# Shared expert with its bias in PSUM and quarters in turn; row statistics inside the first attention's steps

## The chip, the cores and the metric

One core of one Trainium2 chip runs the whole program in one launch. The metric is device microseconds of that core. The engines are TensorE (PE in the rows, PEld its weight loads), VectorE (DVE), ScalarE (ACT), GpSimd (POOL) and SyncE (SP). Each works through its own instructions in order and waits for the others by semaphores. TensorE's clock has two levels here, 1.2 and 2.4 GHz; the profile shows the granted share of the higher one.

## What is computed

Two layers on x (32 batches of 128 rows, 128 wide). In the kernel a batch is a tile, and four tiles are a group (8 groups).

```python
x = x + xattn0(layernorm(x), ctx)    # 16 heads, rope, softmax
x = x + ffn0(layernorm(x))           # the stage that changes
x = x + xattn1(layernorm(x), ctx)
x = x + ffn1(layernorm(x))

# ffn0, per row of h = layernorm(x)
var = mean(h * h)
n = h * rsqrt(var + 1e-8) * norm_weight
shared = relu(n @ sw1 + sb1) @ sw2 + sb2        # 128 -> 512 -> 128
probs = sigmoid(n @ router_w.T)                 # 8 experts, the two highest
w = scores / (sum(scores) + 1e-6)
routed = sum over the two: w_e * (relu(n @ ew1[e] + eb1[e]) @ ew2[e] + eb2[e])
out = shared + routed
```

## The kernel before

**Stages.** `build` runs consts, `attention(0)`, `ffn0`, `attention(1)`; the second feed-forward is part of the last. Between blocks all engines meet at a barrier. By the profile attention 0 ends at 213 us, the shared expert at about 366, the routed blocks at about 605.

**Attention 0** is one hand-written order of steps t, one tile b = t entering per step, with later pieces of tiles t-1 to t-4 beside it. In a step VectorE does: pieces for a later group, `add_x(t-4)` (residual addition of the tile that leaves, line 574), `maxima(t,0)` and `maxima(t,1)` (568), `normalise(t-3)` (579, 582), `maxima(t,2)` and `maxima(t,3)`. TensorE makes the scores whose maxima are taken in four units of two products, `p1` (682), in two banks: units 2 and 3 wait until the maxima of units 0 and 1 have been read. Step t's unit 3 waits for `negmax` 4b+2, that is, for `maxima(t,1)`.

**ffn0, the row statistics.** The layer norm and the RMS norm after it need one mean and one scale per row. VectorE's `statistics(g)` (1095, 1099) makes BN_STATS and BN_AGGR of the four tiles of a group, GpSimd's `scales(g)` (938, 941) the factor, VectorE's `norm(g)` (1107) the normalised rows. TensorE transposes them (`transposes`, 1323), ScalarE's `copy_xT` (1005, 1008) takes them to SBUF and makes the high part, GpSimd's `x_low` (946) the low part. `logits` (1336) feed the router. `split_weights(n)` (ScalarE 1013, VectorE 1114) splits expert n's two weight matrices, one expert per group, beside the shared expert.

**ffn0, the shared expert.** Products are exact: three matmuls of high and low parts (`exact`, 1344), each with 512 columns. A group has four quarters hb of the hidden width. `up(g)` makes all four, each in its own PSUM bank (0 to 3); ScalarE's `relu` (1019) adds the bias and writes `hid`, ScalarE's `high` (1025) its high part, VectorE's `lows` (1238) the low part; `down(g)` makes the result, `copy_out` (1030) adds the second bias, `transpose_out` (1368) turns it back and `accumulate` (1243) adds it to x. TensorE's order is: up(0), up(1), prefix(0), then for each g: logits, down(g), transpose_out(g-1), transposes(4+g), up(g+2).

**ffn0, the router.** For each half of the tiles (h = 0 and 1) VectorE runs `route` (1137 to 1160) on the probabilities, TensorE `prefix` (1376, 1377), VectorE `places` (1181 to 1222), which ends in the slots of each row, and `block_experts` (1226 to 1232). Then GpSimd scatters the 16 tiles of the half to DRAM, two indirect DMAs a tile (`scatter`, 953), in the first half with `scales` and `x_low` of groups 4 to 7 in between, in the second without anything in between.

**ffn0, the routed blocks.** 78 blocks of 128 rows, a software pipeline on TensorE (`block_transpose` 1417, `block_up` 1427 to 1432, `hidden_transpose` 1439, `block_down` 1450 to 1456) with ScalarE (1073, 1081, 1088) and VectorE (1298, 1305, 1312). Its first transpose waits for all eight `accumulate`s. The blocks of the second half wait for the second half's scatters. When the first half's 39 blocks are stored, GpSimd gathers their results by 32 indirect DMAs in a row (994).

## Time and profile before

| | us |
|---|---|
| median of 3 runs (890.45 to 896.68) | 893.9 |
| the profiled execution | 899.99 |
| its span, first to last instruction | 898.3 |
| TensorE busy, share of the span | 729.0, 81% |
| VectorE busy | 546.2, 61% |
| ScalarE busy | 513.7, 57% |
| GpSimd busy | 316.2, 35% |

A row of the timeline gives start, duration, engine and line, operation, output and inputs, the number of instructions that it merges, and in brackets the idle time of the engine before it with what ended it. "issue" is a wait that the profile doesn't name, "remote" a release from a source that it doesn't know. Ends of matmuls are modelled, so a late release is seen at the waiting engine. The profiled execution is 6.1 us above the median.

### The profile page before, as it was taken

The numbers are of one execution on the slowest core, as the hardware profiler recorded it, in microseconds if no ns is written. First come the engines' busy times: TensorE is split into PE (matmuls) and PEld (weight loads), VectorE is DVE, ScalarE is ACT, GpSimd is POOL, SyncE is SP. The second block draws the span as 40 slices with busy tenths as digits, with TensorE's granted clock in tenths as the row PEclk, the third lists the DMA queues.
The fourth block names the chain that finished last, engine by engine and source line by source line (L and its number), as shares of the span: only waits on it lengthen the run. The fifth ranks groups of instructions, "written<-read, shape, count | busy, mean of one in ns | idle before, by whom it ended". The sixth has DMA issues, their size and how long they took to land. (4 is left out here: it accounts for less than half of the span.)

```text
span 898.3 us, 19540 instructions
## 1 busy us (share of the span) xinstructions
PE 729.0 (81%) x6654; PEld 537.9 (60%) x6654; DVE 546.2 (61%) x1395; ACT 513.7 (57%) x824; POOL 316.2 (35%) x495
## 2 busy tenths in 40 slices
PE   6889999994757762799995199978388899998997
PEld 5556666663636541588884088876255566665553
DVE  6788887774645770355551056647477898776573
ACT  4468888883535750355551055545167778886343
POOL 5755544214388457000007600003555632212110
PEclk8999999997659985799997589999769999999699
DMA  6696554611012231012122212116945555600001
GB/s 199 99 147 144 112 103 105 127 31 49 24 61 82 70 94 53 18 53 67 45 58 58 71 33 64 34 33 156 144 110 88 97 76 73 87 10 2 12 36 47
DMA packets 72370, 66.77 MB, mean 74 GB/s; under 512 B 8115, under 2 KB 63317, under 8 KB 72021
## 3 DMA queue, kind: packets, MB, share of 16 engines
q1 hardware_dynamic: 57764, 51.88, 28.4%
q0 software_dynamic: 4096, 8.40, 3.4%
q10 hardware_dynamic: 10416, 5.25, 2.2%
q8 instruction: 58, 0.95, 0.5%
q14 instruction: 36, 0.29, 0.1%
HBM read 21.55 MB, written 16.65 MB: 43 GB/s over the span
## 5 line engine op out<-in xcount | busy, mean ns | idle before, releaser
L568 DVE TENSOR_REDUCE a_negmax<-psum 128x4 f32<-128x512 f32 x256 | 164.4, 684 | 4.4 <-PE psum L682 3.7
L438 ACT ACTIVATE temp<-psum 128x1024 f32<-128x1024 f32 x128 | 131.0, 1024 | 23.0 <-PE psum L693 12.5
L1305 DVE TENSOR_TENSOR f_h_lo<-psum,f_h_hi 128x512 fp32r<-128x512 f32 x78 | 53.9, 691 | 101.0 <-ACT f_h_hi L1088 96.2
L682 PE MATMUL psum<-a_k_stack,a_q_stack 96*128 96x256 bf16 x512 | 82.1, 279 | 6.7 <-DVE a_negmax L568 2.7
L707 PE MATMUL psum<-temp,a_v_st 128*18 128x128 f32 x2048 | 81.6, 277 | 5.1 <-ACT a_q_stack L453 1.1
L953 POOL DMA_INDIRECT xs<-scratch,slots x64 | 66.7, 1043 | 49.3 <-DVE slots L1222 31.2
L693 PE MATMUL psum<-a_q_stack,a_k_stack 128*128 128x128 bf16 x1024 | 80.1, 222 | 3.7 <-issue 1.3
L1081 ACT ACTIVATE f_hid<-psum 128x512 f32<-128x512 f32 x78 | 46.6, 597 | 55.5 <-PE psum L1432 44.8
L693 PEld LDWEIGHTS psum<-a_q_stack,a_k_stack 128*128 128x128 bf16 x1024 | 61.6, 99 | 27.5 <-issue 27.3
L373 POOL CAST a_nm_cols<-a_negmax 128x16 bf16<-128x16 f32 x64 | 13.5, 212 | 177.9 <-DVE a_negmax L568 177.5
L707 PEld LDWEIGHTS psum<-temp,a_v_st 128*18 128x18 f32 x2048 | 46.8, 97 | 46.8 <-issue 39.6
L660 PE MATMUL psum<-scratch,attn_w 128*128 128x512 f32 x96 | 55.0, 656 | 18.1 <-DVE a_rest_k L561 10.4
L453 ACT ACTIVATE a_q_stack<-psum 32x1024 bf16<-32x1024 bf16 x64 | 65.0, 1016 | 2.8 <-PE psum L715 1.3
L1073 ACT ACTIVATE f_x_hi<-psum,f_nw 128x128 fp32r<-128x128 f32 x78 | 28.6, 368 | 63.4 <-PE psum L1417 45.1
L1450 PE MATMUL psum<-f_w,f_h_hi 128*128 x312 | 57.0, 306 | 4.3 <-ACT f_h_hi L1088 2.5
L1429 PE MATMUL psum<-f_w,f_x_hi 128*128 x78 | 46.6, 598 | 16.9 <-issue 16.9
L1439 PE MATMUL psum<-ident,f_hid 128*128 128x128 f32 x312 | 48.5, 280 | 10.3 <-issue 10.3
L682 PEld LDWEIGHTS psum<-a_k_stack,a_q_stack 96*128 96x128 bf16 x512 | 43.9, 99 | 20.5 <-DVE a_negmax L568 7.0
L994 POOL DMA_INDIRECT f_x_hi<-ys,slots x16 | 15.1, 945 | 116.3 <-DVE f_hid L1312 111.8
L1439 PEld LDWEIGHTS psum<-ident,f_hid 128*128 128x128 f32 x312 | 39.9, 145 | 21.9 <-issue 11.8
L1456 PE MATMUL psum<-f_w,f_h_lo 128*128 x312 | 51.1, 287 | 0.0
L1088 ACT ACTIVATE f_h_hi<-psum 128x512 fp32r<-128x512 f32 x78 | 46.2, 593 | 6.3 <-PE psum L1439 3.3
(231 smaller groups left out, 1688.1 us busy)
## 6 DMA issues: line engine op xcount, KB each, us to landing
a_k_stack<-a_k_parts SPq DMA_DIRECT2D x192, 64.0 KB
a_q_stack<-a_q_parts SPq DMA_DIRECT2D x96, 128.0 KB
xs<-zeros ACTq DMA_DIRECT2D x8, 640.0 KB, 5.1
f_w_in<-in_f_w SPq DMA_DIRECT2D x18, 256.0 KB
scratch<-xs SPq DMA_DIRECT2D x18, 256.0 KB, 3.4
ys<-f_hid SPq DMA_DIRECT2D x18, 256.0 KB, 2.4
scratch<-in_ctx SPq DMA_DIRECT2D x16, 256.0 KB, 5.8
x<-in_x SPq DMA_DIRECT2D x8, 256.0 KB, 5.9
```

The lines of the kernel that those rows point to most:

```text
L438: nc.scalar.activation(pt[:, unit].rearrange("p a b t -> p (a b t)"), ps[:, P2_BANK:P2_BANK + 2].rearrange("p a n -> p (a n)"), ACT.Exp, s ...
L453: nc.scalar.activation(rows, nm_psum[STACK_ROWS:P].unsqueeze(1).to_broadcast([MAX_ROWS, BLK, P]), ACT.Copy).then_inc(s["nm_out"], 1)
L568: nc.vector.tensor_reduce(negmax[:, b % 2, :, 2 * unit:2 * unit + 2].rearrange("p n b -> p b n"), ps[:, P1_BANK + unit % 2].rearrange("p ( ...
L660: nc.tensor.matmul(ps[:, A_BANK], weights[w][swapped], (self.xT, self.cT)[w][:, g % 2], start=True, stop=True).then_inc(s["mm_" + qk[w]], 1)
L682: last = nc.tensor.matmul(ps[:, P1_BANK + unit % 2, 2 * j * P:2 * (j + 1) * P], q_cols(b, blk, STACK_ROWS), k_cols(b, blk, STACK_ROWS, sli ...
L693: last = nc.tensor.matmul(ps[:, P2_BANK + par, bass.ts(j, P)], k_cols(b, blk, P, par), q_cols(b, blk, P), start=True, stop=True)
L707: last = nc.tensor.matmul(ps[32 * j:32 * j + V_COLS, PV_BANK, bass.ts(half, P)], v_st[:, b % 2, c0:c0 + V_COLS], pt[:, half, par, j], star ...
L953: pool.indirect_dma_start(self.xs[:], bass.IndirectOffsetOnAxis(self.slots[:, b, n:n + 1], 0), xn[:, b], None,).then_inc(self.scattered[h] ...
L1305: nc.vector.tensor_tensor(h_lo[:, n % 2], ps[:, H_BANKS[n % 2]], h_hi[:, n % 2], ALU.subtract,).then_inc(s["bh_lo"], 1)
L1439: last = nc.tensor.transpose(ps[:, H_BANKS[k % 2], bass.ts(hb, P)], hid[:, k % 2, bass.ts(hb, P)], self.ident[:])
L1450: nc.tensor.matmul(bank[:, 0:2 * P], h_hi[:, k % 2, bass.ts(hb, P)], w[:, e, c:c + 2 * P], start=hb == 0, stop=False)
L1456: last = nc.tensor.matmul(bank[:, 0:P], h_lo[:, k % 2, bass.ts(hb, P)], w[:, e, c:c + P], start=False, stop=hb == HB - 1)
```

## The change

- **Row statistics.** In attention 0, VectorE makes BN_STATS and BN_AGGR of the tile that was added in the step before, right behind `add_x` and ahead of `maxima(t,0)`; the last tile's come after the last step. `statistics` of ffn0 and its waits are gone.
- **Bias.** The shared bias is split into three bf16 rows (`s_rows`, by three small DMAs of SyncE ahead of expert 2's load) and multiplied with ones into each bank as the first of four matmuls. ScalarE's `relu` and the tile `hid` are gone from this part: `high` reads PSUM with ReLU, VectorE's `low` takes maximum with zero and subtracts in one operation on PSUM. VectorE's `split_biases` moves from behind group 0 to the very start.
- **Quarters.** TensorE goes up(0), prefix(0), then for each g and quarter: down(g,hb), up(g+1,hb), with transpose_out(g-1) behind quarter 0 and transposes(4+g), logits(3+g) and prefix(1) behind quarter 1. `up` now waits for `h_lo` of the same quarter of the group before. ScalarE and VectorE follow, with the two weight splits of a group apart and `norm(4+g)` behind low(g+1,1) and the first split. `block_experts(0)` moves from ahead of the first lows to behind group 0.
- **GpSimd.** The memsets of `b1_rows` and `b2_rows` move behind the low parts of group 3, `scales(4)` ahead of the first scatter; the others come one group earlier, `x_low` two tiles earlier.

```diff
+                    def row_statistics(b):
+                        dve.wait_ge(s["x_add"], b + 1)
+                        nc.vector.bn_stats(self.row_bn[:, b % 2], self.x[:, b]).then_inc(s["row_stats"], 1)
+                        dve.wait_ge(s["row_stats"], b + 1)
+                        nc.vector.bn_aggr(self.row_mv[:, b], self.row_bn[:, b % 2]).then_inc(s["row_mv"], 1)
...
                         if 0 <= t - 4 < B:
                             add_x(t - 4)
+                        if l == 0 and 0 <= t - 5 < B:
+                            row_statistics(t - 5)
                         if 0 <= t < B:
                             maxima(t, 0)
                             maxima(t, 1)
...
+                    if l == 0:
+                        row_statistics(B - 1)
...
                     for n, e in enumerate(order):
+                        if n == 2:
+                            sp.wait_ge(s["b_low"], 1)
+                            for part in range(3):
+                                sp.dma_start(s_rows[part:part + 1], b_parts[E0 * HB:NE * HB, part]).then_inc(s["s_rows"], 16)
...
-                    nc.gpsimd.memset(b1_rows[:], 0.0).then_inc(s["rows_zero"], 1)
-                    nc.gpsimd.memset(b2_rows[:], 0.0).then_inc(s["rows_zero"], 1)
...
                         x_low(g)
-
+                    nc.gpsimd.memset(b1_rows[:], 0.0).then_inc(s["rows_zero"], 1)
+                    nc.gpsimd.memset(b2_rows[:], 0.0).then_inc(s["rows_zero"], 1)
+
+                    scales(G // 2)
...
-                        g = G // 2 + (b - 2) // 3
+                        g = G // 2 + 1 + (b - 2) // 3
                         if (b - 2) % 3 == 0 and b >= 2 and g < G:
                             scales(g)
-                        g = G // 2 + (b - 6) // 3
-                        if (b - 6) % 3 == 0 and b >= 6 and g < G:
+                        g = G // 2 + (b - 4) // 3
+                        if (b - 4) % 3 == 0 and b >= 4 and g < G:
                             x_low(g)
...
+                    def high(g, hb):
                         act.wait_ge(s["up"], HB * g + hb + 1)
-                        wait(act, s["h_lo"], HB * (g - 1) + hb + 1)
-                        nc.scalar.activation(hid[:, hb], ps[:, UP_BANK + hb], ACT.Relu,
-                                             bias=b1[:, HB * SH + hb:HB * SH + hb + 1]).then_inc(s["relu"], 1)
...
-                        nc.scalar.activation(h_hi[:, hb], hid[:, hb], ACT.Copy).then_inc(s["h_hi"], 1)
+                        nc.scalar.activation(h_hi[:, hb], ps[:, UP_BANK + hb], ACT.Relu).then_inc(s["h_hi"], 1)
...
+                    for hb in range(HB):
+                        high(0, hb)
                     for g in range(G):
...
+                        if g + 1 < G:
+                            high(g + 1, 0)
+                        split_weights(g + 1, 0)
+                        if g + 1 < G:
+                            high(g + 1, 1)
+                            high(g + 1, 2)
+                        copy_out(g)
+                        if g + 1 < G:
+                            high(g + 1, 3)
+                        split_weights(g + 1, 1)
                         if g < G // 2:
                             copy_xT(G // 2 + g)
...
+                    def low(g, hb):
+                        dve.wait_ge(s["h_hi"], HB * g + hb + 1)
+                        wait(dve, s["down"], HB * (g - 1) + hb + 1)
+                        nc.vector.scalar_tensor_tensor(h_lo[:, hb], ps[:, UP_BANK + hb], 0.0, h_hi[:, hb].bitcast(F32),
+                                                       ALU.max, ALU.subtract).then_inc(s["h_lo"], 1)
...
-                    statistics(0)
-                    statistics(1)
+                    split_biases()
                     for g in range(G // 2):
                         norm(g)
...
                     places(0)
-                    block_experts(0)
+                    for hb in range(HB):
+                        low(0, hb)
                     for g in range(G):
-                        lows(g)
-                        split_weights(g + 1)
+                        if g + 1 < G:
+                            low(g + 1, 0)
+                            low(g + 1, 1)
+                        split_weights(g + 1, 0)
                         if g < G // 2:
-                            if g < 3:
-                                statistics(5 + g)
                             norm(4 + g)
+                        if g + 1 < G:
+                            low(g + 1, 2)
+                            low(g + 1, 3)
+                        split_weights(g + 1, 1)
+                        if g > 0:
+                            accumulate(g - 1)
                         if g == 0:
-                            split_biases()
+                            block_experts(0)
...
+                    ones = ones16[0:3].unsqueeze(1).to_broadcast([3, GB, P])
...
+                        wait(pe, s["h_lo"], HB * (g - 1) + hb + 1)
+                        bank = ps[:, UP_BANK + hb]
+                        nc.tensor.matmul(bank, s_rows[:, bass.ts(hb, P)], ones, start=True, stop=False)
+                        exact(bank, ws_hi[:, 0, bass.ts(hb, P)], ws_lo[:, 0, bass.ts(hb, P)],
+                              x_hi[:, g], x_lo[:, g], False, True).then_inc(s["up"], 1)
...
-                    up(0)
-                    up(1)
+                    for hb in range(HB):
+                        up(0, hb)
                     prefix(0)
                     pe.wait_ge(s["xT"], G // 2)
                     for g in range(G):
...
+                        for hb in range(HB):
+                            down(g, hb)
+                            if g + 1 < G:
+                                up(g + 1, hb)
+                            if hb == 0 and g > 0:
+                                transpose_out(g - 1)
+                            if hb == 1 and g < G // 2:
+                                transposes(G // 2 + g)
+                            if hb == 1 and 0 < g <= G // 2:
+                                logits(G // 2 + g - 1)
+                            if hb == 1 and g == 5:
+                                prefix(1)
```

## Rows read from the trace of the kernel before

**Rows 1.** Busy by stretch: us; PE, PEld, DVE, ACT, POOL; PEclk, DMA, GB/s.

```profile
180.00:200.00 20.00, 19.37 (x282) 12.89 (x280) 15.06 (x35) 17.30 (x23) 2.62 (x12) 1.00 0.12 35
262.00:366.00 104.00, 59.85 (x236) 45.95 (x234) 49.72 (x116) 49.05 (x87) 64.97 (x67) 0.76 0.21 70
```

**Rows 2.** Timeline of VectorE and TensorE in attention 0, steps 5 and 31.

```profile
68.39 1.29 DVE L568 TENSOR_REDUCE a_negmax<-psum 128x4 f32<-128x512 f32 x2
...
197.44 0.29 DVE L574 TENSOR_TENSOR x<-psum,x 128x128 f32<-128x128 f32 x1 [1.19 <-PE psum L719]
197.66 1.29 DVE L568 TENSOR_REDUCE a_negmax<-psum 128x4 f32<-128x512 f32 x2
...
198.78 0.62 PE L682 MATMUL psum<-a_k_stack,a_q_stack 96*128 96x256 bf16 x4
```

**Rows 3.** Timeline of VectorE in attention 0: statistics of a tile and what follows.

```profile
23.60 0.28 DVE L527 BATCH_NORM_STATS2 a_bn<-x 128x6 f32<-128x128 f32 x1
...
24.03 0.60 DVE L538 TENSOR_SCALAR scratch<-x,a_mv,a_rstd 128x128 f32<-128x128 f32 x2
```

**Rows 4.** Timeline of ScalarE, VectorE and TensorE at the shared expert's entry.

```profile
217.18 0.27 ACT L1035 ACTIVATE f_b_src<-psum 36x128 f32<-36x128 f32 x1 [5.09 <-PE psum L1381]
...
219.95 1.12 DVE L1107 TENSOR_SCALAR scratch<-x,f_mv,f_scale 128x128 f32<-128x128 f32 x4 [4.07 <-POOL f_scale L941]
...
233.69 0.77 PE L1344 MATMUL psum<-f_x_hi,f_ws_hi 128*128 128x512 f32 x1
...
260.94 0.21 DVE L1120 CAST f_b_parts<-f_b_src 45x128 bf16<-45x128 f32 x1
...
261.75 0.28 DVE L1126 TENSOR_TENSOR f_b_parts<-f_b_rest,f_b_parts 45x128 bf16<-45x128 f32 x1
```

**Rows 5.** Timeline of VectorE and TensorE, group 0, and VectorE's part of a group.

```profile
242.36 0.42 DVE L1181 TENSOR_TENSOR_SCAN attn_w<-psum,zero 128x128 f32<-128x128 f32 x1 [3.04 <-PE psum L1377]
...
248.13 0.77 PE L1344 MATMUL psum<-f_h_hi,f_ws_hi 128*128 128x512 f32 x1 [5.81 <-DVE f_h_lo L1238]
...
284.78 0.68 DVE L1243 TENSOR_TENSOR x<-psum,x 128x512 f32<-128x512 f32 x1
...
294.68 1.28 DVE L1114 TENSOR_TENSOR f_w<-f_w_in,f_w 128x512 fp32r<-128x512 f32 x2
295.89 1.10 DVE L1107 TENSOR_SCALAR scratch<-x,f_mv,f_scale 128x128 f32<-128x128 f32 x4
296.91 0.68 DVE L1243 TENSOR_TENSOR x<-psum,x 128x512 f32<-128x512 f32 x1
```

**Rows 6.** Timeline of all engines at the end of the shared expert.

```profile
320.57 0.98 POOL L953 DMA_INDIRECT xs<-scratch,slots  x1 [17.31 <-DVE slots L1222]
...
335.45 0.69 DVE L1243 TENSOR_TENSOR x<-psum,x 128x512 f32<-128x512 f32 x1 [0.72 <-remote]
...
341.55 0.84 PE L1368 MATMUL psum<-ident,temp 128*128 128x128 f32 x4
...
360.00 0.69 DVE L1243 TENSOR_TENSOR x<-psum,x 128x512 f32<-128x512 f32 x1 [23.86 <-remote]
...
366.55 0.66 PE L1417 MATMUL psum<-ident,scratch 128*128 128x128 f32 x2 [4.63 <-DVE x L1243]
```

**Rows 7.** Timeline of VectorE in the routed blocks before and beside the gathers.

```profile
471.77 0.41 DVE L1312 TENSOR_REDUCE f_hid<-psum 128x128 f32<-128x256 f32 x1
...
474.25 0.41 DVE L1312 TENSOR_REDUCE f_hid<-psum 128x128 f32<-128x256 f32 x1
...
500.79 0.42 DVE L1312 TENSOR_REDUCE f_hid<-psum 128x128 f32<-128x256 f32 x1 [14.76 <-remote]
...
518.84 0.41 DVE L1312 TENSOR_REDUCE f_hid<-psum 128x128 f32<-128x256 f32 x1
```

**Rows 8.** The scatters' line and the gathers' (every second): min/median/max ns, first and last start.

```profile
L953 POOL DMA_INDIRECT xs<-scratch,slots x64: 954/958/4797, 247.3 to 359.9; - x64
...
L994 POOL DMA_INDIRECT f_x_lo<-ys,slots x16: 940/944/957, 473.9 to 511.4; - x16
```

More of the change, by code:

```diff
@@ L141, in build @@
             self.zero = self.sb("zero", [P, 1])
+            self.row_bn = self.sb("row_bn", [P, 2, 6])
+            self.row_mv = self.sb("row_mv", [P, B, 2])
             self.iota8 = self.sb("iota8", [P, 8])
@@ L1232, in block_experts @@
                         nc.vector.tensor_copy(block_of[:, HSLOT * h:HSLOT * (h + 1)], blockf[:]).then_inc(s["block_of"], 1)
-                    def lows(g):
-                        for hb in range(HB):
-                            dve.wait_ge(s["h_hi"], HB * g + hb + 1)
-                            wait(dve, s["down"], HB * (g - 1) + hb + 1)
-                            nc.vector.tensor_tensor(h_lo[:, hb], hid[:, hb], h_hi[:, hb], ALU.subtract,
-                                                    ).then_inc(s["h_lo"], 1)
+                    def low(g, hb):
[3 more added lines that the diff above has]
+                                                       ALU.max, ALU.subtract).then_inc(s["h_lo"], 1)
                     def accumulate(g):
```

94 lines of the change are left out of this document (25 added, 69 removed).

## Prediction

> **What bounds the kernel now.** I read four views, in this order. First, busy time by stretch [rows 1]: late in attention 0 TensorE is busy 19.37 of 20 us, so whatever makes TensorE wait there lengthens it. The shared expert is bound by no engine: from 262 to 366 TensorE, VectorE and ScalarE are busy 60, 50 and 49 of 104 us, and the granted clock averages 0.76, so it moves between 1.2 and 2.4 GHz. Second, the timeline inside attention steps [rows 2, 3], to see how long after VectorE's maxima TensorE uses the banks. Third, the timeline of the shared expert [rows 4, 5], to see which wait ends last in each group. Fourth, what happens beside GpSimd's long runs of indirect DMAs [rows 6 to 8]. There TensorE's results are released very late: the four transposes at 341.55 take 0.84 us, yet VectorE's addition that needs them idles 23.86 us and starts at 360.00, when the last scatter is issued (359.9). The routed blocks show the same beside the gathers (the second issued at 473.9, the last at 511.4): one block in 2.48 us before them (471.77 to 474.25), then only three more up to 518.84. I call this a slow stretch; its cause the profile doesn't say.
>
> **Attention 0: row statistics.** Each tile's two operations now stand between the residual addition (L574) and the first two maxima (L568). Two starts show their price on VectorE: from 23.60 to 24.03, 0.43 us [rows 3]. They don't fall into a gap: VectorE idles before L574 (1.19 us at 197.44, released by TensorE), not behind it. TensorE's second L682 group of a step reuses the two banks that these maxima free. In step 31 the maxima end at 197.66 + 1.29 = 198.95; the four products of that group start at 198.78, their second pair some 0.2 us later (four in 0.62), just when it may [rows 2]. Read like this, 23 of the steps 5 to 31 are as tight, the first at 68.39, the last at 197.66, with 0.06 to 0.17 us; in steps 7, 11, 15 and 19 transposes or products for a later group lie between, and there is room for the 0.43. So 23 x 0.43, less what slack there is (0.03 a step beyond the release's own 0.06), is 9.2; I take +9. Behind the waiting product is all of TensorE's step, which has next to no idle time to give back. Bounds: 0 if TensorE makes it up, 27 x 0.43 = 11.6 if no step has slack. A gain is excluded, as nothing is taken out. The last tile's statistics add 0.4 after the last step.
>
> **Entry of the shared expert.** Removed: VectorE's statistics before and between the norms, and GpSimd's two big memsets ahead of the scales. The first norm starts at 219.95, after 4.07 us of waiting for a scale [rows 4]. Now the scales come earlier, but VectorE first splits the biases, which waits for ScalarE's bias copy (217.18 + 0.27) and takes 1.1 us (260.94 to 262.03): 217.5 + 1.1 + 0.4 = 219.0. So that norm gains only 0.9 us; what is late next is the copy and the DMA before it. The later norms follow without statistics between them, and TensorE's chain of transposes and logits becomes the limit: I put the first up product at 231, not 233.69. The memsets move behind the low parts, ahead of the slots: hidden under the routing, and if that cover were gone they would put off the first scatter, and through it only the later groups' low parts. SyncE's three added DMAs stand ahead of expert 2's load, whose own wait ends later; TensorE needs them at 231, when they are long in.
>
> **Group 0.** Before, 24 up products stand ahead of the prefix, now 12 and 4 bias products: 16 of 512 columns at 1.2 GHz, 0.43 each, 6.8 us. The prefix's result comes at 238, not 242.3; the places and slots follow it, 4.4 earlier. The low parts now follow without the block table ahead: down(0) at 242.6 instead of 248.13 [rows 5].
>
> **Groups 1 to 7.** A group took 12.1 us (addition to addition, 284.78 to 296.91) [rows 5]. Now TensorE has 24 + 4 products (28 x 0.21 = 6.0 at 2.4 GHz), 8 transposes 0.9, logits 1.0: 7.9 us. But groups 0 to 3 keep a serial wait: the transposes of group 4+g stand right behind up(g+1,1), and the norm they need comes behind low(g+1,1) and a weight split. From the end of up: ScalarE's pass and its release 0.8, low 0.7 (0.69 is VectorE's time for 128x512 from PSUM at 360.00), split 0.6 (half of the pair at 294.68), norm 1.1 (295.89), release 0.1: 3.3 us. That makes 11.2, and with some low clock (rows of before average 0.76) 13. So the alternation gives little: group 0 (28 x 0.43 + 3.3 from 242.6) ends near 258, group 3 at 292 to 297, group 4, without a norm, at 300 to 306; I take 303. Behind it come low, split and addition 2.9, routing 3.9 (the prefix waits for it), lows, splits and addition 6.3, places 4.0: slots and scatters from 320.5 (317 to 324), as before (320.57) [rows 6]. Then table and gates 1.9, the last lows, down(7), copy, transposes and addition 6.1: the shared expert ends at 328.5, not at 366.
>
> **What that end is worth.** The 32 scatters (one in 1.27 us, from 320.57 to 359.9 in the rows) end at 361 as before. Releases were late after them to 366.55, and after the gathers to about 518 [rows 6 to 8]. The routed blocks now fall into this: slowness began by 335.45, where a first addition is released late, 15 us into the scatters at most, and within 28 us of the first gather. So blocks begun at 328.5, 8 us into the scatters, get at most one through ahead of it (by the scatters' own case two or three, which is inside the range) and, as beside the gathers, three in it: four by 366, worth 4 x 2.48 = 9.9 us. I take -10. Bounds: 0, if none gets through, and 366.5 - 328.5 = -38, if nothing is slow. I take the near end because both long unbroken runs show it; the first run of scatters, which doesn't, is broken by other GpSimd work.
> The Trainium skill (SBUF — State Buffer, "Who interferes with whom") says that DMA never contends with a compute engine, and that TensorE and ScalarE never wait on anyone. By that the blocks would run at their full rate under the scatters, and the sum would be that of the first rival. This trace doesn't agree where TensorE's releases lie beside indirect DMAs: VectorE idles 14.76 us before 500.79.
> ScalarE loses the ReLU pass and gains no time by it, as it isn't last in a group.
>
> **Sum** against the profiled execution (898.3 span, 899.99 in all, 6.1 above the median of 893.9): +9 - 10 = -1. What entry and groups gain lies inside the -10. Median: 893.
>
> **The rivals.** Forecast, chance 0.54: attention +9, stage -10, 893; its own range 884 to 903 (cost 5 to 12, gain 4 to 15).
> No slow stretch in the blocks, 0.20: -38 + 9 = -29, 865. For: beside the first scatters TensorE works at its usual rate. Against: [rows 7].
> Statistics hidden, 0.10: TensorE makes up the 0.43 elsewhere in the step: -10, 884. Against: its 19.37 of 20 us.
> Slower, 0.16: the 3.3 us wait in each group keeps the clock at 1.2 GHz. Then groups 1 to 3 take 28 x 0.43 + 3.3 = 15.3 and more, group 4 13.5: it ends at 317.5, the scatters start at 335 and end at 375.5, the slow stretch at 380.5, less four blocks 370.6: +4 against 366.5, with +9 it is +13, 907. It decides once a group takes over 14.5 us. For: the average of 0.76. Against: it was reached with more idle time.
>
> **How the numbers follow.** A measurement of this kernel can't tell about 1% from no change: 885 to 902.8. Forecast: 0.46 within, 0.04 on each side. No slow stretch: faster. Statistics hidden: half and half. Faster 0.04 + 0.20 + 0.05 = 0.29; same 0.46 + 0.05 = 0.51; slower 0.04 + 0.16 = 0.20. The range reaches from 862, in the fast rival, to 903, and leaves out mostly the slow one.
>
> **What would show it.** Tight attention steps become 0.4 us longer, with VectorE's maxima as TensorE's releaser. Relative to attention's end, the first up product comes 3 us and down(0) 5.5 us earlier. In groups 0 to 3 TensorE idles 3.3 us for a norm. The last addition comes 8 us after the second scatters start, and then about four blocks, not fourteen, pass beside them. The forecast is wrong if blocks run at 2.48 us there, if the first scatters turn slow too, or if attention's steps keep their length.

## The result, and the profile after

| | before | after |
|---|---|---|
| median, us | 894.6 (10 runs) | 918.15 (10 runs) |
| lowest to highest | 890.45 to 901.12 | 910.79 to 926.45 |
| ratio, 95% interval | | 1.0258 (1.022 to 1.0295) |
| span of the profiled execution | 898.3 | 916.4 |

The change makes the kernel 2.6% slower. The forecast was 893, within 862 to 903; the rival that ended slower had 907. Some executions take 1 to 2% longer at a lower granted clock; the ratios leave these out, the medians don't.

The stages first: busy time by stretch, in the columns of [rows 1]. The third row is the whole stage from the last row statistics to the last accumulation.

```profile
180.00:200.00 20.00, 18.75 (x269) 12.24 (x272) 15.64 (x41) 16.51 (x22) 2.64 (x12) 1.00 0.17 49
266.00:361.00 95.00, 74.25 (x264) 45.57 (x262) 45.14 (x101) 32.79 (x57) 40.98 (x41) 0.82 0.20 65
218.70:361.00 142.30, 105.59 (x358) 66.47 (x358) 66.55 (x164) 45.67 (x79) 69.69 (x78) 0.73 0.19 59
```

In attention 0, TensorE is busy 18.75 of 20 us where it was 19.37. The timeline of one late step, VectorE and TensorE's score products, answers to [rows 2]:

```profile
197.57 0.29 DVE L576 TENSOR_TENSOR x<-psum,x 128x128 f32<-128x128 f32 x1 [1.01 <-PE psum L731]
197.78 0.28 DVE L581 BATCH_NORM_STATS2 row_bn<-x 128x6 f32<-128x128 f32 x1
198.09 0.18 DVE L583 BATCH_NORM_AGGREGATE row_mv<-row_bn 128x2 f32<-128x6 f32 x1
198.19 1.27 DVE L570 TENSOR_REDUCE a_negmax<-psum 128x4 f32<-128x512 f32 x2
...
198.92 0.39 PE L694 MATMUL psum<-a_k_stack,a_q_stack 96*128 96x256 bf16 x2
199.52 0.39 PE L694 MATMUL psum<-a_k_stack,a_q_stack 96*128 96x256 bf16 x2 [0.20 <-DVE a_negmax L570]
199.84 0.63 PE L719 MATMUL psum<-temp,a_v_st 128*18 128x128 f32 x16
...
202.78 1.27 DVE L570 TENSOR_REDUCE a_negmax<-psum 128x4 f32<-128x512 f32 x2
```

The mechanism is the one foretold: the maxima start later, and the second pair of products waits for them. But from these maxima to those of the next step it is 4.59 us, against 4.39 before: the price is 0.20, not 0.43. Before, four products ran from 198.78 and the values' products (now L719) came at 199.49, 0.71 behind; now it is 0.92. So the later pair took up part of a gap that TensorE already had behind it.

The middle of the shared expert, the timeline of TensorE from the wait for the norm of group 5 on, answers to the group of [rows 5]:

```profile
275.23 1.11 PE L1322 MATMUL psum<-ident,scratch 128*128 128x128 f32 x4 [3.04 <-DVE scratch L1107]
...
281.24 0.63 PE L1343 MATMUL psum<-f_h_hi,f_ws_hi 128*128 128x512 f32 x1
281.67 0.63 PE L1343 MATMUL psum<-f_h_hi,f_ws_lo 128*128 128x512 f32 x1
...
284.29 0.40 PE L1343 MATMUL psum<-f_h_hi,f_ws_hi 128*128 128x512 f32 x1
284.53 0.40 PE L1343 MATMUL psum<-f_h_hi,f_ws_lo 128*128 128x512 f32 x1
284.76 0.39 PE L1343 MATMUL psum<-f_h_lo,f_ws_hi 128*128 128x512 f32 x1
285.08 0.38 PE L1356 MATMUL psum<-f_ones,f_s_rows 3*128 3x512 bf16 x1
285.39 0.50 PE L1343 MATMUL psum<-f_x_hi,f_ws_hi 128*128 128x512 f32 x1
...
287.16 0.63 PE L1372 MATMUL psum<-ident,temp 128*128 128x128 f32 x4 [0.80 <-DVE x L1241]
...
292.75 0.66 PE L1322 MATMUL psum<-ident,scratch 128*128 128x128 f32 x4 [3.04 <-DVE scratch L1107]
```

L1356 is the bias product, three bf16 rows by ones; L1343 are the exact products. Read the distances between starts, not the durations. The wait is 3.04 us, as forecast (3.3). Behind it two products are 0.43 apart (281.24 to 281.67: 1.2 GHz), and only from about 284 on 0.23 to 0.24 (2.4 GHz). Around a bias product it is 0.32 and 0.31, and the product behind that comes 0.34 later. And there is a third wait that I hadn't seen, 0.80 us for the accumulation L1241. From wait to wait the group took 17.5 us. VectorE's accumulations give the groups' pace and the end (the same timeline):

```profile
286.33 0.68 DVE L1241 TENSOR_TENSOR x<-psum,x 128x512 f32<-128x512 f32 x1
...
302.98 0.68 DVE L1241 TENSOR_TENSOR x<-psum,x 128x512 f32<-128x512 f32 x1
...
320.50 0.69 DVE L1241 TENSOR_TENSOR x<-psum,x 128x512 f32<-128x512 f32 x1
...
330.47 0.68 DVE L1241 TENSOR_TENSOR x<-psum,x 128x512 f32<-128x512 f32 x1
...
360.31 0.69 DVE L1241 TENSOR_TENSOR x<-psum,x 128x512 f32<-128x512 f32 x1 [1.27 <-PE psum L1372]
```

16.7 and 17.5 us with a norm, 10.0 without. So the second half's slots come late, and with them the scatters. GpSimd, VectorE and one row of ScalarE in what follows answer to [rows 6]:

```profile
346.80 0.96 POOL L966 DMA_INDIRECT xs<-scratch,slots  x1 [19.49 <-DVE slots L1221]
...
372.71 0.35 DVE L1297 SCALAR_TENSOR_TENSOR f_x_lo<-psum,f_nw,f_x_hi 128x128 fp32r<-128x128 f32 x1 [1.91 <-issue]
...
386.69 0.96 POOL L966 DMA_INDIRECT xs<-scratch,slots  x1 [0.30 <-issue]
...
390.51 0.60 ACT L1098 ACTIVATE f_h_hi<-psum 128x512 fp32r<-128x512 f32 x1 [9.20 <-remote]
...
391.14 0.69 DVE L1304 TENSOR_TENSOR f_h_lo<-psum,f_h_hi 128x512 fp32r<-128x512 f32 x1 [18.08 <-ACT f_h_hi L1098]
392.02 0.42 DVE L1311 TENSOR_REDUCE f_hid<-psum 128x128 f32<-128x256 f32 x1 [0.19 <-remote]
```

The last scatter is issued at 386.69, and VectorE stands still for 18.08 us up to 391.14. It waits for ScalarE's h_hi, and that one reads what TensorE wrote and had waited 9.20 us, with `remote` as releaser again. The fourth block's x_lo, VectorE's first piece of a block (372.71), shows how far the blocks got ahead of it: four had entered the pipeline, and none came out, for the first output addition is at 392.02. From about 403 on they run at 2.47 us. Where the 18.1 us are, by starts in both traces:

| | before | after | difference |
|---|---|---|---|
| last residual addition of attention 0 | 212.82 | 217.59 | +4.8 |
| first exact up product | 233.69 | 238.52 | +4.8 |
| first second-half scatter | 320.57 | 346.80 | +26.2 |
| last accumulation of the shared expert | 365.61 | 360.31 | -5.3 |
| output addition (L1311) of the eighth routed block | 392.63 | 410.10 | +17.5 |
| first gather | 472.65 | 489.89 | +17.2 |
| span | 898.3 | 916.4 | +18.1 |

So the shared expert ends 5.3 us earlier, and the routed blocks are 17.5 us later. The scatters decide: they end 26.8 us later (359.9 to 386.7), and the blocks follow them 9.3 us more closely, as their pipeline is already filled.

The 5.3 us are no gain of the new order. In the kernel before, the last two accumulations themselves lie in the slow stretch (VectorE idles 23.86 us before 360.00 [rows 6]). The experiments with breaks show both ends without it.

### The profile page after: what moved, and what is told of

The parts are those of the page before. It is cut to its first block and busy times, and to the rows that moved or that the text cites. A ratio compares the mean times of both kernels' runs of the same rounds, so it can differ in the third digit from the quotient of the medians.

```text
span 916.4 us, 19619 instructions
## 1 busy us (share of the span) xinstructions
PE 750.1 (82%) x6686; PEld 535.4 (58%) x6686; DVE 545.1 (59%) x1395; ACT 496.4 (54%) x792; POOL 311.7 (34%) x495
## 3 DMA queue, kind: packets, MB, share of 16 engines
HBM read 21.55 MB, written 16.65 MB: 42 GB/s over the span
## 5 line engine op out<-in xcount | busy, mean ns | idle before, releaser
L570 DVE TENSOR_REDUCE a_negmax<-psum 128x4 f32<-128x512 f32 x256 | 163.7, 682 | 5.5 <-PE psum L694 4.9
L694 PE MATMUL psum<-a_k_stack,a_q_stack 96*128 96x256 bf16 x512 | 86.0, 280 | 13.7 <-DVE a_negmax L570 10.5
L719 PE MATMUL psum<-temp,a_v_st 128*18 128x128 f32 x2048 | 81.7, 277 | 4.6 <-ACT temp L440 2.2
L966 POOL DMA_INDIRECT xs<-scratch,slots x64 | 62.8, 981 | 45.6 <-DVE slots L1221 27.8
L705 PEld LDWEIGHTS psum<-a_q_stack,a_k_stack 128*128 128x128 bf16 x1024 | 60.7, 98 | 26.8 <-issue 26.5
L719 PEld LDWEIGHTS psum<-temp,a_v_st 128*18 128x18 f32 x2048 | 46.0, 97 | 45.3 <-issue 37.0
L1444 PE MATMUL psum<-ident,f_hid 128*128 128x128 f32 x312 | 48.9, 281 | 17.2 <-issue 17.2
L1034 ACT ACTIVATE f_h_hi<-psum 128x512 fp32r<-128x512 f32 x32 | 19.1, 596 | 72.4 <-PE psum L1343 72.4
L1098 ACT ACTIVATE f_h_hi<-psum 128x512 fp32r<-128x512 f32 x78 | 46.2, 592 | 18.1 <-remote 15.0
L1455 PEld LDWEIGHTS psum<-f_w,f_h_hi 128*128 128x128 f32 x312 | 43.7, 197 | 16.1 <-issue 16.1
```

The source lines that it names most:

```text
L570: nc.vector.tensor_reduce(negmax[:, b % 2, :, 2 * unit:2 * unit + 2].rearrange("p n b -> p b n"), ps[:, P1_BANK + unit % 2].rearrange("p ( ...
L694: last = nc.tensor.matmul(ps[:, P1_BANK + unit % 2, 2 * j * P:2 * (j + 1) * P], q_cols(b, blk, STACK_ROWS), k_cols(b, blk, STACK_ROWS, sli ...
L705: last = nc.tensor.matmul(ps[:, P2_BANK + par, bass.ts(j, P)], k_cols(b, blk, P, par), q_cols(b, blk, P), start=True, stop=True)
L719: last = nc.tensor.matmul(ps[32 * j:32 * j + V_COLS, PV_BANK, bass.ts(half, P)], v_st[:, b % 2, c0:c0 + V_COLS], pt[:, half, par, j], star ...
L966: pool.indirect_dma_start(self.xs[:], bass.IndirectOffsetOnAxis(self.slots[:, b, n:n + 1], 0), xn[:, b], None,).then_inc(self.scattered[h] ...
L1444: last = nc.tensor.transpose(ps[:, H_BANKS[k % 2], bass.ts(hb, P)], hid[:, k % 2, bass.ts(hb, P)], self.ident[:])
```

## The experiments

Four groups: what makes the groups long, what the statistics cost, what the slow stretch is, and all of it together. Ratios are to the kernel before, timed beside each; the medians of before lay between 893.9 and 898.8.

**The norm moved to the front of its group** (norm_first), on the changed kernel:

```diff
 for g in range(G):
+    if g < G // 2:
+        norm(4 + g)
     if g + 1 < G:
         low(g + 1, 0)
         low(g + 1, 1)
     split_weights(g + 1, 0)
-    if g < G // 2:
-        norm(4 + g)
```

> The changed kernel with one move: in groups 0 to 3 of the shared expert the norm of group 4+g comes ahead of low(g+1,0) on VectorE, not behind low(g+1,1) and a weight split. Theory (the wait for that norm, 3.04 us in each group, and the half clock in the 6 to 7 us behind it make the groups 14.4 to 17.5 us long, so the second scatters start late, and the slow stretch lies beside them): the 3.04 us waits go, groups take 11 to 13 us, slots of the second half come near 328 instead of 345.86, the last scatter near 370 instead of 388, and the time falls by about as much, 17 us: 901 (895 to 906). Rival A (the four bias products a group, with their changes between bf16 and fp32r, keep the groups long): groups stay over 14 us and the time falls by less than 5: over 913. Rival B (the slow stretch doesn't hang on the scatters): the slots come earlier, but the routed blocks get through no earlier and the time stays within 3 us of 918.

Measured: 901.4 us, 1.0062 (1.0028 to 1.0096), the time that the theory gave. In its timeline the accumulations are 10.4 us apart, less than the 11 to 13 expected, and GpSimd's second scatters start at 325.29:

```profile
288.58 0.68 DVE L1241 TENSOR_TENSOR x<-psum,x 128x512 f32<-128x512 f32 x1
...
298.99 0.68 DVE L1241 TENSOR_TENSOR x<-psum,x 128x512 f32<-128x512 f32 x1
...
325.29 0.95 POOL L966 DMA_INDIRECT xs<-scratch,slots  x1 [19.50 <-DVE slots L1221]
```

The stretch between these two accumulations, in the changed kernel and in norm_first, in the columns of [rows 1]:

```profile
286.33:302.98 16.65, 12.81 (x45) 7.67 (x44) 5.58 (x12) 5.21 (x10) 9.12 (x9) 0.79 0.17 56
288.58:298.99 10.41, 9.61 (x45) 6.09 (x44) 6.89 (x13) 5.22 (x10) 8.24 (x8) 1.00 0.30 94
```

16.65 less 10.41 is 6.24 us: the wait's 3.04, and 3.2 that the granted clock accounts for (0.79 against 1.00 of 16.65 us is 3.5). In the next group it is 17.52 less 10.41, 7.1 us. Taking away one wait gives back 17 of the change's 23.6 us. Both rivals fall as they were put; that the bias products cost much too is shown below.

**The wait filled with products** (fill). Ahead of those transposes TensorE runs eight fp32r products of 128x512, of no use, into the bank that they write next:

```diff
 if hb == 1 and g < G // 2:
+    fill(G // 2 + g)
     transposes(G // 2 + g)
```

> The changed kernel with eight products more in each of groups 0 to 3 (128x512 fp32r, into the bank that the transposes write next), put where TensorE waits 3.04 us for the norm of group 4+g; their results are overwritten and the output is the same. Theory (the half clock behind the wait costs more than the wait): TensorE stays at or near 2.4 GHz through the wait, the 6 to 7 us at half clock behind it become 3 to 4, each group is 2 to 3 us shorter, the second slots come 8 to 12 us earlier, and the time falls by about that: 906 to 911. Rival (the clock falls for another reason, or only the wait itself counts): the clock behind the wait stays at half, the groups keep their length or grow by 0.4 us (eight products at 1.2 GHz take 3.4 us, the wait 3.04), 917 to 921.

Measured: 914.8 us, 1.0181 (1.0109 to 1.0253). Against the changed kernel that is 3 us less by the medians and 7 by the ratios, where 7 to 12 were expected, and the interval is 6 us to each side: the times don't decide here. (The profiled execution had a span of 920.2, with 4.5 us more in the first two steps of attention 0; only the groups are read.) Its accumulations are 15.2, 13.7 and 10.0 us apart where they were 16.65, 17.5 and 10.0. Two waits of its timeline of TensorE, and the products behind them:

```profile
293.09 1.98 PE L1329 MATMUL psum<-f_x_hi,f_ws_hi 128*128 128x512 f32 x8
296.38 0.63 PE L1322 MATMUL psum<-ident,scratch 128*128 128x128 f32 x4 [1.31 <-issue]
...
298.41 0.63 PE L1350 MATMUL psum<-f_h_lo,f_ws_hi 128*128 128x512 f32 x1
...
308.33 2.02 PE L1329 MATMUL psum<-f_x_hi,f_ws_hi 128*128 128x512 f32 x8
311.60 0.63 PE L1322 MATMUL psum<-ident,scratch 128*128 128x128 f32 x4 [1.24 <-issue]
...
313.41 0.40 PE L1350 MATMUL psum<-f_h_lo,f_ws_hi 128*128 128x512 f32 x1
```

In the second case TensorE keeps 2.4 GHz right through (a product takes 0.40), and the group is 3.8 us shorter with the wait still there. In the first it falls to half clock all the same (0.63), though for less long. Of the four waits, two keep the full clock. So the clock's loss is separate from the wait's, and it can be had back by work of no use; but not reliably, and the wait itself stays.

**The bias products left out** (no_bias). The matmul of three bias rows by ones goes, and the output lacks the shared expert's first bias:

```diff
-nc.tensor.matmul(bank, s_rows[:, bass.ts(hb, P)], ones, start=True, stop=False)
 exact(bank, ws_hi[:, 0, bass.ts(hb, P)], ws_lo[:, 0, bass.ts(hb, P)],
-      x_hi[:, g], x_lo[:, g], False, True).then_inc(s["up"], 1)
+      x_hi[:, g], x_lo[:, g], True, True).then_inc(s["up"], 1)
```

> The changed kernel without the 32 bias products of the shared expert: the first layer's bias of the shared expert is left out, so this part of the computation is missing. Theory (a bias product costs more than its 0.21 us, because of what stands around it when TensorE goes between fp32r and bf16: about 0.4 us of the 2.1 a quarter takes at half clock, 1.6 to 2 us a group): the groups are 1.5 to 2.5 us shorter, seven of them bring the second slots 10 to 15 us earlier, and the time falls by about that: 903 to 909. Rival (the groups are set by the wait for the norm and by VectorE's and ScalarE's passes, and the bias products lie beside these): under 4 us, 914 to 919.

Measured: 902.4 us, 1.0111 (1.0054 to 1.0169), just below the expected 903 to 909. Two groups with a norm take 13.7 us instead of 16.65 and 17.5, at the same waits of 3.04. So taking a bias product out is worth 3.0 / 4 = 0.75 us and more there, where I had put 0.21. Not all of it is the product itself: between those two accumulations the granted clock averages 0.88 without the bias products and 0.79 with them, and that is some 1.9 of the 3.0 us (an estimate: 0.21 of 16.65 us less 0.12 of 13.67). In the group behind, with no wait for a norm and at full clock in both kernels, it is 9.97 against 8.38 us, 0.40 a product. By the starts it is a little more: a down and an up quarter take 284.63 to 286.55 = 1.92 us in the trace of norm_first at full clock; six products at 0.235 would be 1.41, so 0.5. Why the clock comes back sooner without them isn't shown.

One by one, this part and the norm's place give back 16 and 17 us, together more than the 23.6 that the change lost. So the two effects overlap, and no run takes out both.

**The statistics alone** (attention_only): the kernel before, with the row statistics in attention 0 and without those of the feed-forward stage.

> The kernel before with the row statistics alone: taken in the steps of attention 0, and taken out of the feed-forward stage; its shared expert is as before. Theory from the changed kernel's trace (attention 0 ends 4.8 us later, the first up product comes 1.3 us nearer to it, and the second scatters, not the groups, set the end of the stage): +2 to +5 us, 897 to 900. Rival (my prediction's size, 0.4 us in each of 23 steps): +9 less 3, 901 and more. Rival (the statistics taken off VectorE in the groups let the second scatters start earlier): 0 or less, 891 to 895.

Measured: 904.2 us, 1.0081 (1.0046 to 1.0116), that is +7.3, above the +2 to +5 of my theory. Its profile (of the longest of its ten executions) has steps of 5.45 and 4.60 us like the changed kernel's (5.22 and 4.39 before), 5.0 us over the attention; the first up product comes 21.6 us behind the last addition instead of 20.9. So the prediction's +9 - 3 was nearly right in time by luck, and not in its working: it is 5 in attention 0, and a loss and no gain of 3 at the entry. Some 1.5 more lie in attention 1, where steps 3 and 4, by the starts of their residual additions, take 6.10 and 6.57 us against 5.62 and 5.57, though nothing in its code differs. Of the thirteen profiled kernels with the row statistics, eleven have these two steps at 12.3 to 13.3 together; no_bias has 11.6 and wider_memset 11.1, like the three kernels without them (11.2). So this part can't be put down to the statistics, and no run tells what makes it.

**The statistics in the gap** (stats_in_gap):

```diff
+if l == 0 and 0 <= t - 5 < B:
+    row_statistics(t - 5)
 if 0 <= t - 4 < B:
     add_x(t - 4)
-if l == 0 and 0 <= t - 5 < B:
-    row_statistics(t - 5)
```

> The changed kernel with the row statistics of tile t-5 ahead of the residual addition of tile t-4 in each step of attention 0, not behind it; nothing else. Theory (the 0.43 us lengthens a step because it stands between that addition and the maxima; ahead of the addition VectorE idles some 1.2 us for TensorE): the steps go back from 5.45 and 4.59 to 5.22 and 4.39 us, attention 0 ends 4.5 to 5 us earlier, and the time is 913 (911 to 914.5), the later half of the last steps included. Rival (VectorE's whole work in a step sets its length, wherever the statistics stand): the steps stay at 5.45 and 4.59, 917 to 919.

Measured: 914.8 us, 1.0213 (1.0152 to 1.0275). VectorE in two steps of its timeline:

```profile
198.33 0.28 DVE L581 BATCH_NORM_STATS2 row_bn<-x 128x6 f32<-128x128 f32 x1
198.65 0.18 DVE L583 BATCH_NORM_AGGREGATE row_mv<-row_bn 128x2 f32<-128x6 f32 x1
199.61 0.29 DVE L576 TENSOR_TENSOR x<-psum,x 128x128 f32<-128x128 f32 x1 [0.78 <-PE psum L731]
...
204.00 0.29 DVE L576 TENSOR_TENSOR x<-psum,x 128x128 f32<-128x128 f32 x1 [0.77 <-PE psum L731]
```

4.39 us a step again. The same two operations cost nothing on the other side of the addition, where VectorE waits for TensorE anyway. From the first residual addition to the last it is 149.7 us, against 154.9 in the changed kernel and 149.9 before. The time agrees with both readings: its difference to the changed kernel is small against the width of its interval, and only the steps decide.

**Breaks between the indirect DMAs.** GpSimd does a power of 128x4 values, of no use, behind every fourth DMA: in the changed kernel's gathers alone (gathers_broken), and in both the second scatters and the gathers of the kernel before (before_broken).

```diff
+def pause():
+    breaks.append(nc.gpsimd.tensor_tensor(self.scrap[:, 4:8], self.scrap[:, 0:4], self.half[:, 0:GB],
+                                          ALU.pow).then_inc(s["scrap"], 1))
+    pool.wait_ge(s["scrap"], len(breaks) + 1)
...
 for b in range(HALF):
     for n in range(2):
         pool.indirect_dma_start(yg[n][:, b], None, self.ys[0:HBLK * P],
...
+    if b % 2 == 1:
+        pause()
```

> The changed kernel with a 1.04 us GpSimd operation (a power on 128x4 values of no use) behind every fourth gather of the routed half; the 32 second scatters are left as they are, as a control. In the changed kernel five blocks took from 491.50 to 541.62 beside the gathers, against 2.47 us each elsewhere, so 37.7 us are lost there. Theory 1 (an unbroken run of indirect DMAs is what makes TensorE's releases late, and other GpSimd work in between cures it, as in the first scatter run): the blocks keep 2.5 to 3 us each beside the gathers, and the time falls by 25 to 37: 881 to 893. Theory 2 (the number of indirect DMAs issued makes the lateness, breaks or not): the slow stretch becomes longer by eight operations, 10 us: 925 to 930. Theory 3 (what counts is that the blocks run under indirect DMAs at all): the same as theory 2 in time, but no block at 2.47 us from the first gather on.

> The kernel before, with the 1.04 us GpSimd operation behind every fourth indirect DMA, in the second scatters and in the gathers. Theory 1 (unbroken runs make TensorE's releases late; the breaks cure it in both places): the additions of groups 6 and 7 come near 336 to 342 instead of 360 and 365.61, the first blocks with them, which is worth 18 to 24 us, and the gathers' stretch gives 27 as in the changed kernel: 843 to 855. Theory 2 (only gathers, which write SBUF, profit): 27 us, 865 to 870. Theory 3 (the slow stretch of the scatters follows the scatters' own end, which the breaks put off by 10 us): 870 to 880.

Measured: gathers_broken 891.2 us, 0.9943 (0.9907 to 0.9979), 27 below the changed kernel; before_broken 849.1 us, 0.9491 (0.9441 to 0.9541), 45 below the kernel before. By the times theory 1 holds in both places. The other theories fall: the number of DMAs is the same, GpSimd's run is longer, and the time is far shorter. The cure isn't complete: eight blocks beside the gathers still take 3.4 to 5.3 us in gathers_broken, where 2.5 to 3 were expected. The scatters there, left unbroken, still held the blocks: the first output addition comes at 395.0, after scatters up to 388.4.

**Breaks behind every tile** (before_every_tile, after_every_tile): the same operation behind every two DMAs, on either kernel.

> The kernel before with the 1.04 us GpSimd operation behind every tile's two indirect DMAs in the second scatters and the gathers. With it behind every fourth DMA (849) twelve blocks still took 3.2 to 4.6 us instead of 2.47; in the kernel with everything together, with a break behind every two, only one block took 3.0. Theory (releases are late by as long as the DMA run since the last break): the twelve blocks go to 2.5 to 3 us, worth 10 to 18: 831 to 839. Rival (the breaks' number doesn't matter, the rest came from elsewhere): 846 to 852.

> The changed kernel with the same breaks behind every tile's two indirect DMAs, both places: with the run before it, this compares the two kernels with the slow stretches gone. Theory (the change itself makes the attention 5 us longer and the shared expert 10 to 15 us longer; the slow stretches pass these on but don't make them): 15 to 22 us above the kernel before with the same breaks. Rival (the loss is that the slow stretch moved into the routed blocks; without it nothing is lost in the shared expert's stage): 3 to 7 us above it, the attention's part.

Measured: 843.5 us, 0.9427 (0.9365 to 0.9489), and 860.3 us, 0.9603 (0.955 to 0.9656). The first gained 6 where I had expected 10 to 18, and its interval overlaps that of before_broken; but in its trace no routed block takes over 3 us any more, where twelve did. The kernels are 16.8 us apart, in the forecast of 15 to 22. The last accumulations of the shared expert, in before_every_tile and in after_every_tile:

```profile
343.77 0.69 DVE L1257 TENSOR_TENSOR x<-psum,x 128x512 f32<-128x512 f32 x1 [0.81 <-PE psum L1382]
```

```profile
361.03 0.69 DVE L1255 TENSOR_TENSOR x<-psum,x 128x512 f32<-128x512 f32 x1 [1.27 <-PE psum L1386]
```

With the slow stretches gone in both, the change makes the shared expert end 17.3 us later, not 5.3 earlier, which is about what the two times differ by. (From down(0), at 251.6 and 251.9 in these two traces, it is 16.9.) So the slow stretch didn't make the loss. In the kernel before it stands in the last two groups of the shared expert and puts off their end by at least 22 us (365.61 against 343.77); that is why the changed kernel's end looks early in the table above.

**All together** (together, together_unbroken): statistics in the gap, norm first, accumulate(g-1) ahead of split_weights(g+1, 0), with and without the breaks behind every tile.

> The changed kernel with all of it: row statistics in the gap ahead of the addition; the norm of group 4+g first in its group; the accumulation of group g-1 ahead of the weight split, not behind it (TensorE waited 0.80 us in each group for it); and the GpSimd operation behind every tile's two indirect DMAs, in the second scatters and in the gathers. By the single runs: 918 - 5 (statistics) - 17 (norm) - 27 to 35 (gathers) - 10 to 18 (second scatters), and 3 to 5 for the accumulation: 845 to 860. If breaks at every tile are worse than at every second one, or the scatters keep their slow stretch (they now take 16 x 1.04 us more), 865 to 875.

> The three changes of order of the kernel with everything together (statistics in the gap, norm of group 4+g first, accumulation early), without the GpSimd operations between the indirect DMAs. Theory (the second scatters start near 314 instead of 345.86, end near 354, and the routed blocks get on only behind them; the gathers' stretch stays): 918 - 32 of the scatters' start, less the few blocks that can't pass ahead of the slow stretch any more: 882 to 892, so 60 to 70 above the 822 with the breaks. Rival (once the shared expert is short, releases are late for another reason): over 895.

Measured: 821.8 us, 0.9211 (0.9147 to 0.9274), and 890.0 us, 0.9924 (0.9882 to 0.9966). The second is in its forecast; the first is 23 us below the 845 expected at the least, and no run tells where the rest comes from. Three windows of the kernel with breaks (shared expert; blocks under the scatters; blocks under the gathers, the last of which is issued at 484, and behind them):

```profile
246.00:323.00 77.00, 70.44 (x290) 43.92 (x290) 51.91 (x114) 35.11 (x61) 48.58 (x49) 0.94 0.26 83
323.00:360.00 37.00, 35.98 (x247) 31.60 (x247) 17.66 (x42) 21.41 (x45) 30.86 (x31) 0.95 0.25 75
455.00:505.00 50.00, 50.00 (x363) 44.66 (x362) 33.47 (x90) 29.20 (x61) 26.33 (x26) 1.00 0.26 71
```

The clock is 0.94 in the shared expert. The blocks run under both DMA runs at 0.95 and 1.00, with TensorE busy 36 of 37 and 50 of 50 us. It is 2.6% below the kernel before with the same breaks (843.5; 2.3% by the ratios): once the norm, the accumulation and the statistics stand where they are covered, the change is a gain. Without the breaks 5 of the 72 us are left.

**How long a break must be** (together_short, wider_memset, five_memsets). In place of the power: one memset of 128x4; one of 128x124; five of 128x4, each waiting for the one before.

> The kernel with everything together, the break being a memset of 128x4 values (well under 0.3 us) in place of the 1.04 us power. Theory A (that GpSimd does anything else, with the wait for its own semaphore, is what frees the releases): 815 to 823, as with the long break or a little less. Theory B (the time free of indirect DMAs counts): the releases are late again in part, blocks of 3 us and more beside the gathers, 830 to 860.

> The same with one memset of 128x124 values as the break, about twice as long as the one of 128x4 (0.12 us). If the length decides gradually, part of the slow stretch goes: 860 to 882. If there is no effect short of a break of half a microsecond or so: 884 to 890, as with the short memset.

> The kernel with everything together, the break behind every tile's two indirect DMAs being five memsets of 128x4 values, one behind the other, each waiting for the one before it. One such memset took 0.12 us with some 0.27 us until the next DMA, so five come to 0.6 to 1.9 us. Theory A (the length of the break decides): as with the 1.04 us power, 815 to 830, blocks at 2.5 us beside the gathers. Theory B (the kind decides: a power occupies GpSimd otherwise than a memset): as with the single memset, 880 and more, a little longer for the added time.

Measured: 886.2 (0.9903, 0.987 to 0.9937), 887.3 (0.9891, 0.9852 to 0.9929) and 820.4 us (0.9146, 0.9091 to 0.9201). The first is above both theories (815 to 823 and 830 to 860): one short memset frees next to nothing. GpSimd between two tiles' DMAs in five_memsets, at the scatters and at the gathers, then in wider_memset:

```profile
336.38 0.96 POOL L967 DMA_INDIRECT xs<-scratch,slots  x1 [0.30 <-issue]
337.34 0.75 POOL L977 MEMSET scrap<- 128x4 f32 x5
338.70 0.96 POOL L967 DMA_INDIRECT xs<-scratch,slots  x1 [0.61 <-POOL scrap L977]
...
432.96 0.76 POOL L977 MEMSET scrap<- 128x4 f32 x5
433.99 0.95 POOL L1022 DMA_INDIRECT f_x_hi<-ys,slots  x1 [0.27 <-POOL scrap L977]
```

```profile
335.71 0.96 POOL L967 DMA_INDIRECT xs<-scratch,slots  x1 [0.30 <-issue]
336.67 0.21 POOL L976 MEMSET scrap<- 128x124 f32 x1
337.17 0.97 POOL L967 DMA_INDIRECT xs<-scratch,slots  x1 [0.28 <-POOL scrap L976]
```

From the end of one DMA instruction to the start of the next it is 1.36 us with the five memsets at the scatters (337.34 to 338.70), 1.03 at the gathers (432.96 to 433.99), and 0.50 with the wide one (336.67 to 337.17); unbroken it is 0.30. 0.50 changes nothing beyond 3 us against the unbroken run (890); five_memsets is as good as the power, and none of its blocks takes over 3 us. So the kind of operation doesn't matter, the pause in the issue of DMAs does: 0.5 us isn't enough where 1.36 is at the scatters, and 1.03 at the gathers. What lies between wasn't tried. A longer pause also makes the DMAs rarer on average (one in 1.26 us unbroken, in 1.36 with the wide memset, in 1.6 and 1.8 with the five); no run parts the pause from the rate.

## Why the prediction was wrong, point by point

- **Attention 0: +9.** Profiled +4.8. The place and the releaser were right (VectorE's maxima L570 hold up the second pair), the number of tight steps too: 23 became longer, counted by the starts of the residual additions (5.22 to 5.45, 4.39 to 4.60). The size was off: 0.43 came down to about 0.22, for I had put TensorE's step behind the waiting product at "next to no idle time", and it gave back half. My bound "0 if TensorE makes it up" was half true. Timed alone, with its side effects, the part costs 7.3.
- **Entry: first up product 3 us nearer.** It came at the same distance from the last addition, 20.9. The scales did come early for the first norms, but the last of the four waited 3.27 us for a scale (VectorE idle up to 230.65) and then took 3.02 us instead of the 1.1 of [rows 5]. I had made TensorE the limit without following GpSimd's queue through x_low to that scale.
- **Group 0: down(0) 5.5 us earlier.** Relative to attention's end it came 1.4 us earlier (251.53 - 217.59 against 248.13 - 212.82). The entry's gain was missing, and an up quarter with its bias product took 2.11 us, not 4 x 0.43 = 1.72.
- **Groups 1 to 7: this step failed.** I took 13 us with 3.3 us of wait; measured were 16.65 and 17.5. The difference, term by term: half clock behind the wait 3.2 instead of 1.8 (+1.4); four bias products at 0.5 instead of 0.21 (+1.2); the wait of 0.80 for the accumulation, which I hadn't listed though it stands just ahead in VectorE's order (+0.8); 24 products at 0.23 to 0.235 instead of 0.21 (+0.5); the wait itself (-0.3). That is +3.6, for the shorter of the two groups read here. No term is large, and two of them aren't independent: without the bias products the clock's loss is smaller too (0.88 against 0.79 granted). The clock's was in my own rival, at 0.16, that "decides once a group takes over 14.5 us", and the group passed that point by the small terms alone.
- **Slots and scatters from 320.5, "as before".** The slots came at 345.86, the scatters at 346.80. That is 4.8 of attention, 4.1 of entry and group 0, and 16.2 between down(0) and the start of routing (251.53 to 331.07, forecast 242.6 to 305.9); from there on my chain was right within 0.2 us (14.8, forecast 14.6). Two sums of the prediction are off by under a microsecond and change nothing: the terms of this chain add up to 320.1, not 320.5, and a cost of 12 less a gain of 4 makes 902, not 903.
- **Shared expert's end at 328.5.** 360.31 + 0.69, 32.5 us later. It is 5 us before the old end only because the slow stretch lay in the old one; without that the order is reversed (361.0 against 343.8, starts).
- **What that end is worth: four blocks, the slow stretch ends with the scatters.** The second half was right: the blocks came when the scatters had ended. Of the first, the size was right and not its cause. The blocks follow the scatters 9.3 us more closely, near the 4 x 2.48 = 9.9 forecast, but no block was finished ahead of them; four were begun, and what is saved is the filling of the pipeline (in the kernel before 8.8 us from the first transpose at 366.55 to the first output addition at 375.31). That the two figures are alike is luck. With the right start of the scatters, the forecast's own rule gives 26.8 - 9.9 = 16.9, against the 17.5 of the table. The Trainium skill (SBUF — State Buffer, "Who interferes with whom") says that DMA never contends with a compute engine; VectorE's 18.08 us beside the scatters, and the 45 us that breaks between DMAs give back in the kernel before, speak against taking the blocks' rate from it where GpSimd issues indirect DMAs. No trace says whether SBUF is where the two meet.
- **The rivals.** "Slower" came nearest: half clock behind each wait, though not through the whole group, as it had it. Its 907 was too low for the reasons above. "No slow stretch" described what the breaks do, not what the change does; I had priced the scatters' stretch at 38 us at most, and both stretches together are worth 51 in the kernel before. "Statistics hidden" was half right.

## What to carry to other kernels

Where two instructions of the same engine can swap, look for the one that waits and put the added work ahead of it, not behind: here the same 0.43 us cost nothing there. A wait of 3 us on TensorE cost twice its length here (6.2 and 7.1 us), since products behind it ran at half clock; price both, and list the waits of every instruction in the new order before adding up a group. And where GpSimd issues many indirect DMAs in a row beside TensorE's work, pauses of 1.35 us behind every two of them were worth 51 us of 895; look for `remote` as releaser beside such a run.

## What the runs showed of the hardware

- Releases by TensorE, as VectorE and ScalarE see them, turned late within some 5 us (gathers) to 20 us (scatters) of the start of an unbroken run of indirect DMAs issued every 1.25 us and stayed so to its end. In the changed kernel five routed blocks took from 491.50 to 541.62 beside the gathers, 50.1 us, where five take 12.4. Pauses of 1.36 us (scatters) and 1.03 us (gathers) behind every two DMAs ended it, pauses of 0.5 didn't. By what path the DMAs hold up the releases, no trace says.
- A bf16 product of three rows between fp32r products of 512 columns cost 0.40 us at 2.4 GHz by the group's length and 0.5 by the starts, instead of one exact product's 0.235. Whether the type or the three rows make it, no run tells.
- Behind each TensorE wait of 3.04 us, in which it had nothing to run, TensorE had a stretch at 1.2 GHz: up to 8.7 us (275.23 to about 283.9 in the trace after), and behind the next wait from about 294 to 301, 1.3 us after it had started again. Eight products put into the wait kept it at 2.4 GHz in two of four groups.
- The first residual addition of attention 0 came between 62.7 and 65.8 us in the sixteen profiled executions. The step behind it took 5.23 us in twelve of them and 6.4 to 9.4 in four, and in two others the third step was 0.7 and 1.9 us longer, with nothing in the code to tell them apart; single profiles are therefore compared step by step, not by their spans.
